# All three tiles of the next batch picked ahead of attention, with rows and chunk steps spread anew

**Trace summary.** How to read it: one execution, slowest core, us unless ns; L and a number is a source line. 1 busy time by engine, 2 the same in 40 slices (tenths; PEclk the granted TensorE clock), 3 DMA queues, 4 the chain that set the end, 5 groups by cost and what they waited for, 6 DMA issues and landing times.

```text
span 6924.6 us, 89815 instructions
## 1 busy us (share of the span) xinstructions
PE 5956.2 (86%) x25104; PEld 4156.7 (60%) x25104; DVE 3254.2 (47%) x14110; ACT 2045.4 (30%) x4406; POOL 4300.9 (62%) x4574
## 2 busy tenths in 40 slices
PE   3698998988898898889889898989889898987877
PEld 2566665565666656566656656665665666665533
DVE  6354452536445253645535364543526354450156
ACT  0132322423232332323233232323223232322332
POOL 2776757667575757757575775757576675757100
PEclk9885766768575676758576675857667685756667
DMA  1211212112121212212121221212121121212000
GB/s 38 78 52 45 55 39 55 46 49 53 42 53 40 55 41 53 53 43 53 41 55 40 55 53 43 53 40 55 40 55 48 47 53 43 53 40 54 14 21 12
DMA packets 165435, 321.93 MB, mean 46 GB/s; under 512 B 82140, under 2 KB 88884, under 8 KB 164718
## 3 DMA queue, kind: packets, MB, share of 16 engines
q0 software_dynamic: 144384, 295.20, 16.2%
q1 hardware_dynamic: 20158, 19.80, 1.0%
q10 hardware_dynamic: 304, 0.07, 0.0%
HBM read 310.17 MB, written 4.61 MB: 45 GB/s over the span
## 4 chain that ended last, share of the span: by engine, by line
PE 58%; DVE 23%; issue 8%; POOL 7%; ACT 3%; DMA 1%; DVEq 0%; ACTq 0%; POOLq 0%; SPq 0%
PE gath L601 9%; POOL store L420 7%; PE accu L470 7%; PE dense L460 6%; PE sims L640 5%; PE accu L646 5%; PE work L529 4%; PE work L633 3%; PE work L628 2%; DVE picks L1203 2%; DVE idxf L1207 2%; DVE picks L1212 2%; DVE ranks L1216 2%; PE dense L461 2%; PE sims L570 2%
## 5 line engine op out<-in xcount | busy, mean ns | idle before, releaser
L420 POOL DMA_INDIRECT store<-in,idx_now x4512 | 4284.2, 950 | 2026.0 <-issue 1359.2
L601 PEld LDWEIGHTS gath<-wbd,store 128*128 128x128 f32 (+1 forms) x9024 | 1631.5, 279 | 371.2 <-issue 250.7
L601 PE MATMUL gath<-wbd,store 128*128 128x8 f32 (+1 forms) x9024 | 1625.1, 320 | 179.0 <-DMA store<-in,idx_now 98.5
L470 PE MATMUL accu<-dense_w,store 128*128 128x375 f32 x2048 | 952.7, 551 | 1.8
L843 ACT ACTIVATE past<-dense,edge 128x375 bf16<-128x375 f32 x1024 | 589.3, 575 | 1021.2 <-PE dense L455 1015.7
L460 PE MATMUL dense<-parts_f,hot 128*128 128x375 bf16 x3072 | 776.3, 368 | 64.1 <-ACT dense_w L851 60.8
L460 PEld LDWEIGHTS dense<-parts_f,hot 128*128 128x128 bf16 x3072 | 286.4, 105 | 489.5 <-issue 409.1
L851 ACT ACTIVATE dense_w<-dense 128x375 f32<-128x375 f32 x1024 | 496.0, 484 | 277.4 <-PE dense L461 263.2
L470 PEld LDWEIGHTS accu<-dense_w,store 128*128 128x128 f32 x2048 | 422.3, 221 | 97.3 <-issue 48.8
L646 PEld LDWEIGHTS accu<-shared 125*125 125x125 f32 x1536 | 332.0, 328 | 152.8 <-issue 150.3
L455 PE MATMUL dense<-ranksT,hot 128*128 128x375 bf16 x1008 | 365.2, 362 | 58.2 <-ACT past L843 58.2
(11 more groups left out here) (268 smaller groups left out, 6624.7 us busy)
## 6 DMA issues: line engine op xcount, KB each, us to landing
store<-in,idx_now POOLq DMA_INDIRECT x4512
x_in<-in SPq DMA_DIRECT2D x16, 187.5 KB, 3.1
store<-in SPq DMA_DIRECT2D x1, 2048.0 KB, 8.3
queries_kept<-n3T SPq DMA_DIRECT2D x16, 93.8 KB, 2.4
h_saved<-h SPq DMA_DIRECT2D x16, 93.8 KB
store<-queries_kept SPq DMA_DIRECT2D x16, 93.8 KB, 2.3
store<-h_saved SPq DMA_DIRECT2D x16, 93.8 KB
out<-store SPq DMA_DIRECT2D x16, 93.8 KB
```

Source lines behind the costliest of these rows:

```text
L420: nc.gpsimd.indirect_dma_start(rows[0:slots, r * PER + i, :], None, kv_table, bass.IndirectOffsetOnAxis(ap=idx_now[0:slots, at:at + 1], ax ...
L470: last = mm(accu[:, 0, 0:S], table[:, h, c, :], dense_w[:, (i - 1) % 2, :], start=(c == 0), stop=(c == CHUNKS - 1))
L601: last = mm(gath[:, 0, at:at + 8], rows[0:slots, r * PER + i, :], wbd[0:slots, t * GATHERS + n, :], start=True, stop=True)
```

**Old kernel.**

| | us |
|---|---|
| median of 3 runs | 6939.57 (6936.24 to 6941.9) |
| the profiled execution's own time | 6926.42 |
| its span | 6924.6 |
| TensorE matmul busy | 5956.2 (86%) |
| VectorE busy | 3254.2 (47%) |
| ScalarE busy | 2045.4 (30%) |
| GpSimd busy | 4300.9 (62%) |
| mean granted TensorE clock | 0.692 |

**Reference program.**

```python
q = (x @ Wq_pk).reshape(b, n, P, HEADS, DIM_KEY).transpose(2, 0, 1, 3, 4)
sim = jnp.einsum('pbnhd,pkhd->pbnhk', q, pk_keys)
scores, idx = jax.lax.top_k(sim, PK_TOPK)
...
final_scores, pk_idx = jax.lax.top_k(score, FINAL_TOPK)
final_indices = jnp.take_along_axis(index, pk_idx, axis=-1)
final_scores = jax.nn.softmax(final_scores, axis=-1)
...
k = jnp.einsum('bnhk,bnhkd->bnhd', kv_scores, keys_table[ind])
v = jnp.einsum('bnhk,bnhkd->bnhd', kv_scores, values_table[ind])
...
attn = jax.nn.softmax(jnp.where(causal, jnp.einsum('bihd,bjhd->bhij', q, k), neg), axis=-1)
```

**Modification.** Round 2 of batch b+1 moves ahead of attention of b, to the other two. The groups of tile 0 (`take_first`) lose their place in round 2 and join the others, so `fill` now deals out 36 groups a batch, not 24. `dense_inputs` is cut into parts that are called inside the gradient. The weights of tiles 0 and 1 are spread (`spread_weights`) in the rounds, those of tile 2 inside the gradient's normalisation, each behind a new wait until the groups that read the old weights are done. The per-place counts (chunk steps, groups) are:

| place | before | after |
|---|---|---|
| rounds | 23, 6; 22, 6; round 2: 0, 12 and 1 | 15, 5 in each of three |
| dense inputs and gradient | 9, 5 | 9, 13 |
| preparation | 11, 6 | 11, 8 |

```diff
-FILL_TURN = ((0, 1), (0, 1))
-FILL_GRADIENT = ((3, 1), (1, 1), (0, 1), (3, 1), (1, 0), (1, 0))
-FILL_PREPARE = ((1, 1), (1, 0), (1, 1), (1, 0), (2, 1), (1, 1), (1, 0), (1, 1), (2, 1))
-FILL_PICKS = (((19, 5), (4, 1)), ((18, 5), (4, 1)))
-FILL_LAST = (45, 12)
+FILL_TURN = ((0, 3), (0, 2))
+FILL_GRADIENT = ((0, 2), (3, 2), (2, 1), (2, 1), (2, 2))
+FILL_PREPARE = ((1, 1), (1, 1), (1, 1), (1, 1), (2, 1), (1, 0), (1, 1), (1, 1), (2, 1))
+FILL_PICKS = (((12, 4), (3, 1)),) * NT
+FILL_LAST = (45, 15)
...
             def fill(b, steps, groups):
 
                 for i in range(max(steps, groups)):
                     if i < groups:
-                        take_group(b, 1 + at_group[0] // GROUPS, at_group[0] % GROUPS)
-                        at_group[0] = (at_group[0] + 1) % (2 * GROUPS)
+                        take_group(b, at_group[0] // GROUPS, at_group[0] % GROUPS)
+                        at_group[0] = (at_group[0] + 1) % (NT * GROUPS)
...
-                between()
+                if following:
+                    turn_ranks(b + 1)
+                    fill(b + 1, *FILL_TURN[0])
                 pe.wait_ge(s["ml_n"], b + 1)
-                picks_taken(turned_picks)
                 turned(sims[:, 1], s["nTm_mm"])
-                between()
+                if following:
+                    pair_scores(b + 1)
+                    fill(b + 1, *FILL_TURN[1])
                 pe.wait_ge(s["nTm_done"], b + 1)
...
                 last.then_inc(s["g_mm"], 1)
+                between()
...
             with nc.tensor.Fori(0, B - 1) as b:
                 prepare(b + 1, FILL_PREPARE)
-                for t in range(2):
+                for t in range(NT):
                     similarities(b + 1, t)
                     for f in FILL_PICKS[t]:
                         fill(b, *f)
                     turn_picks(b + 1, t)
-                attention(b, b * NT + (NT + 2))
-                similarities(b + 1, 2)
-                take_first(b + 1)
-                fill(b + 1, *FILL_TURN[0])
-                turn_picks(b + 1, 2)
-                dense_inputs(b + 1)
-                gradient(b, b * NT + 2 * NT, FILL_GRADIENT)
+                attention(b, b * NT + 2 * NT)
+                gradient(b, True)
...
             def spread_weights(b, t):
                 dve.wait_ge(s["wT_done"], b * NT + t + 1)
+                if not (isinstance(b, int) and b == 0):
+                    dve.wait_ge(s["freed"], b * (NT * GROUPS) + ((t + 1 - NT) * GROUPS + RING))
...
-            def gradient(b):
-                normalise(h2, b + 1, s["ml_stats"], s["ml_var"], s["ml_std"], s["ml_inv"], s["ml_n"])
+            def gradient(b, following):
+                normalise(h2, b + 1, s["ml_stats"], s["ml_var"], s["ml_std"], s["ml_inv"], s["ml_n"],
+                          (lambda: spread_weights(b + 1, 2)) if following else None)
+                if following:
+                    low_part(b + 1)
```

More of the change, by code:

```diff
@@ L57 @@
 FAR = 1024.0
-FILL_TURN = ((0, 1), (0, 1))
-FILL_GRADIENT = ((3, 1), (1, 1), (0, 1), (3, 1), (1, 0), (1, 0))
-FILL_PREPARE = ((1, 1), (1, 0), (1, 1), (1, 0), (2, 1), (1, 1), (1, 0), (1, 1), (2, 1))
-FILL_PICKS = (((19, 5), (4, 1)), ((18, 5), (4, 1)))
-FILL_LAST = (45, 12)
-assert all(sum(f[k] for f in FILL_TURN + FILL_GRADIENT + FILL_PREPARE + FILL_PICKS[0] + FILL_PICKS[1]) == (STEPS + 1, 2 * GROUPS)[k] for k in range(2))
+FILL_TURN = ((0, 3), (0, 2))
[3 more added lines that the diff above has]
+FILL_LAST = (45, 15)
+FILLS = FILL_TURN + FILL_GRADIENT + FILL_PREPARE + sum(FILL_PICKS, ())
+assert sum(f[0] for f in FILLS) == STEPS + 1 and sum(f[1] for f in FILLS) == NT * GROUPS
 HID, E = 256, 8
@@ L473, in dense_step, with turn_ranks @@
                         last.then_inc(s["acc_mm"], 1)
-            def dense_inputs(b):
+            def turn_ranks(b):
                 for h in range(HD):
@@ L480, in dense_inputs, with pair_scores @@
                 last.then_inc(s["rank_mm"], 1)
-                fill(b, *FILL_TURN[1])
+            def pair_scores(b):
                 pe.wait_ge(s["rank_done"], b + 1)
@@ L603, in take_group @@
                 last.then_inc(s["freed"], 1)
-            def take_first(b):
-                for g in range(GROUPS):
-                    take_group(b, 0, g)
             at_group = [0]
@@ L665, in attention @@
                 mix(H - 1).then_inc(s["o_mm"], 1)
-            def gradient(b, turned_picks, fills=()):
-                fills = iter(fills)
+            def gradient(b, following):
+                fills = iter(FILL_GRADIENT if following else ())
                 def between():
                     fill(b + 1, *next(fills, (0, 0)))
-                between()
+                if following:
+                    turn_ranks(b + 1)
+                    fill(b + 1, *FILL_TURN[0])
                 pe.wait_ge(s["ml_n"], b + 1)
-                picks_taken(turned_picks)
                 turned(sims[:, 1], s["nTm_mm"])
-                between()
+                if following:
+                    pair_scores(b + 1)
+                    fill(b + 1, *FILL_TURN[1])
                 pe.wait_ge(s["nTm_done"], b + 1)
@@ L764, in _ @@
             prepare(0)
-            for t in range(2):
+            for t in range(NT):
                 similarities(0, t)
                 turn_picks(0, t)
-            similarities(0, 2)
-            take_first(0)
+            turn_ranks(0)
             fill(0, *FILL_TURN[0])
-            turn_picks(0, 2)
-            dense_inputs(0)
+            pair_scores(0)
+            fill(0, *FILL_TURN[1])
             for f in FILL_GRADIENT:
@@ L792, in _ @@
             attention(B - 1, B * NT)
-            gradient(B - 1, B * NT)
+            gradient(B - 1, False)
             nc.tensor.sem_inc(s["y_bias"], 1)
@@ L855, in dense_step, with log_sums, keep_ranks, high_part @@
                     nc.scalar.copy(kvT[:, HG + h, :], accu[:, 0, 0:S]).then_inc(s["acc_done"], 1)
-            def dense_inputs(b):
+            def log_sums(b):
+                act.wait_ge(s["wgt_done"], b * NT + NT)
+                fn(zlog[:], zsum[:], ACT.Ln).then_inc(s["zlog_done"], 1)
+            def keep_ranks(b):
                 act.wait_ge(s["rank_mm"], b + 1)
                 nc.scalar.copy(ranksT[:], dense[:, :, 0:S]).then_inc(s["rank_done"], 1)
-                fill(b, *FILL_TURN[1])
-                act.wait_ge(s["wgt_done"], b * NT + NT)
-                fn(zlog[:], zsum[:], ACT.Ln).then_inc(s["zlog_done"], 1)
+            def high_part(b):
                 act.wait_ge(s["pair_mm"], b + 1)
                 nc.scalar.copy(parts[:, 0], dense[:, :, 0:S]).then_inc(s["part_hi"], 1)
+            def middle_part(b):
                 act.wait_ge(s["part_rem"], b + 1)
@@ L923, in keep_half @@
                                gath[:, 0, 0:quads * 24].rearrange("p (g m c) -> p m c g", m=3, c=8)[:, :, HG:HG + 2]).then_inc(s["kv_done"], 1)
-            def take_first(b):
-                keep_half(b, 0, 0)
-                keep_half(b, 0, 1)
             at_group = [0]
@@ L936, in fill @@
                         if at_group[0] % HALF_GROUPS == 0:
-                            t, half = 1 + (at_group[0] - 1) // GROUPS, (at_group[0] - 1) % GROUPS // HALF_GROUPS
+                            t, half = (at_group[0] - 1) // GROUPS, (at_group[0] - 1) % GROUPS // HALF_GROUPS
                             keep_half(b, t, half)
-                        at_group[0] %= 2 * GROUPS
+                        at_group[0] %= NT * GROUPS
                     if i < steps:
@@ L967, in attention, with gradient @@
                     nc.scalar.copy(pT[:, 1, :], dense[0:P, 0, 0:S]).then_inc(s["pT_done"], 1)
-            def gradient(b, fills=()):
-                fills = iter(fills)
+            def gradient(b, following):
+                fills = iter(FILL_GRADIENT if following else ())
                 def between():
                     fill(b + 1, *next(fills, (0, 0)))
+                if following:
+                    keep_ranks(b + 1)
+                    fill(b + 1, *FILL_TURN[0])
                 deviation(b + 1, s["ml_var"], s["ml_std"])
-                between()
                 act.wait_ge(s["nTm_mm"], b + 1)
@@ L979, in gradient @@
                 nc.scalar.copy(n3T[:], sims[0:D, 1, 0:S]).then_inc(s["nTm_done"], 1)
-                between()
+                if following:
+                    high_part(b + 1)
+                    fill(b + 1, *FILL_TURN[1])
+                    middle_part(b + 1)
                 act.wait_ge(s["x0_mm"], b + 1)
@@ L988, in gradient @@
                     fn(sg[:, l, :], z, ACT.Sigmoid, bias=mb_s[:, l:l + 1]).then_inc(s["sig_done"], 1)
+                if following:
+                    keep(b + 1)
                 between()
@@ L1031, in _ @@
             keep(0)
-            soften(0, 2)
+            log_sums(0)
             act.wait_ge(s["hot_in"], 16)
             nc.scalar.copy(hot[:].rearrange("p c d -> p (c d)"), table[:, 1].rearrange("p c d -> p (c d)")).then_inc(s["hot_done"], 1)
```

(33 more changed lines are left out.)

**Forecast.** Bound in turns: rounds by VectorE's serial steps, gradient and preparation mostly by TensorE. Per batch +28 - 12 - 4 = +12 us; over 15 batches 180 us, so 6940 + 180 = 7120 us, range 6930 to 7270.

**After the run.** The kernel now needs 4.9% more time.

| | before | after |
|---|---|---|
| median, us | 6939.98 (6935.98 to 6944.67, 8 runs) | 7278.1 (7266.24 to 7297.07, 8 runs) |
| ratio | | 1.0489, 95% interval 1.0476 to 1.0501 |
| span of the profiled execution, us | 6924.6 | 7272.5 |
| TensorE matmul busy | 5956.2 (86%) | 6014.9 (83%) |
| VectorE busy | 3254.2 (47%) | 3248.6 (45%) |

A forecast was written before the change was run, and what follows sets the result against it.

The forecast's parts named there:

- the rounds are VectorE's: Picking rounds: VectorE's serial steps set their length, about 58 us each, still so with 15 row groups instead of 25.
- 4 us off the rounds: Picking rounds: three of about 58 us replace 60.8, 58.1 and 59.5, some 4 us less per batch.
- idle time that takes in work: Gradient and preparation: idle TensorE time of 9.5 and 11.8 us can take in perhaps 12 us per batch.
- ten groups for 28 us: Gradient (eight groups) and preparation (two): at 2.8 us each, the ten moved groups add 28 us per batch.
- a gradient at full clock: Rival: gap-free gradient gets full clock early, fits in 55 us; time near 6880 us; faster by over 0.2% had chance 0.22.

**Why the prediction was right in direction and too small.**

**The cause.** The change took ten of the 36 row groups of a batch from the rounds of picking, where TensorE worked on them while VectorE's serial steps ran, and put eight into the gradient and two into preparation, where TensorE's own work sets the length once they are in (busy for 75.2 of 80.9 and 77.5 of 80.4 us). The rounds kept their length (177.2 us for three before, 176.5 after), while gradient and preparation grew by 18.5 and 4.6 us. That this is the cause, and not the new order of stages, was shown from both sides: with the ten groups back beneath the rounds, and the new order kept, the kernel took 6952.1 us, 1.0013 times the time of before; with the groups moved alone, in the old order, it took 7355.9 us, more than the change's 7278.1.

The forecast was 12 us a batch: 28 us for the ten moved groups, less 12 for idle time that takes them in, less 4 for shorter rounds. Over 15 batches that made 180 us, and so 7120 us in all, in a range of 6930 to 7270.

**Right: the rounds are VectorE's.** The prediction said that fewer groups would not shorten a round. With 42 to 47 us of TensorE's work in place of 50 to 60 the rounds still took 58 to 61 us, and with 24 us in the third round, when the groups were moved in the old order, it took 59.5 as before.

**Too large: 4 us off the rounds.** That came from one batch with a first round of 60.8 us. The mean of 14 batches was 59.3; the change brought it to 57.8, but the other two grew by 0.4 us each. The three together gave 0.7 us.

**Right in number, partly by luck: idle time that takes in work.** TensorE's idle time in gradient and preparation was to take in 12 us of the groups' work; it fell by 9.4 and 3.3 us, 12.7 together. But the groups alone do not account for that: when they were moved in the old order it fell by 7.5 us, and in the new order with the groups back in the rounds by 7.2 us, without them.

**Too small: ten groups for 28 us.** This is the step that failed. TensorE's busy time in the two stages grew by 27.9 + 8.0 = 35.9 us. In the means of the 14 batches the groups themselves are 24.9 + 5.0 = 29.9 us of it (3.0 each; 2.8 was forecast). The other 6.0 us, 3.0 in each stage, are the stages' own work and the chunk steps, unchanged in count: the granted clock of the gradient fell from 0.70 to 0.61 and that of preparation from 0.72 to 0.68, and the prediction had priced the groups alone, not the work beside them. In preparation this work fell back to its old cost when the ten groups went back to the rounds (57.5 to 54.0 us, against 54.5 before). In the gradient it did not: it took 36.7 us with the new order alone, at a clock of 0.63, and 37.4 with the groups moved alone, against 33.5 before, so there either half of the change is enough to raise it.

With the measured terms the sum is 35.9 - 12.7 - 0.7 + 0.2 (attention) = 22.7 us a batch in place of 12. Over 14 passes of the loop that is some 317 us; the rest of the fifteenth pass added 11 and the end, from its gradient on, 49, and the part ahead of the loop gave 29 back, the last two without a term in the forecast: 348 us of span, while the median rose by 338. The range ended at 7270 us, 8 us short.

**The rival that did not come: a gradient at full clock.** It needed the gradient, once filled without gaps, to get the full clock early and to hold 55 us. It had most of the gaps filled (busy for 76.4 of 82.2 us in one batch), but ran at half clock for the first 50 us.

**What the new order gave.** Nothing that can be seen in the time: with the groups back in the rounds it ends 0.13% behind the old order. Yet TensorE had less to do there, 343.5 us a batch in place of 354.6. The groups cost 86.1 us in place of 100.6; before, nearly 13 of them lay in a third round at a clock of 0.50 and cost 44.0 us. Waits took the gain back: TensorE's idle time rose from 44.0 to 56.3 us a batch, and in eight batches it waited 78.3 us for rows, against 1.5 us before. The third round took 65.4 us in the mean, 7.4 of them a wait for rows in one batch. GpSimd spends 0.95 us on a fetch and 0.30 us between two, which makes about 10 us for a group of eight. Whether the new order would win with its rows fetched sooner was not run.

The Trainium skill, "Perfetto Trace Analysis", section "Optimization Strategy", says that where the most-contended engine changes over time, interleaving those regimes can help. The runs agree: groups beneath VectorE's rounds were such an interleaving, and taking ten of them out cost 338 us, putting them back gave 326.

**What to carry to other kernels.**

Before filler work is moved, name for each stage the engine that sets its end: work beneath another engine's chain is free up to that chain's length, and taking it away shortens nothing, while the same work in a stage that its own engine fills costs its whole length. Equal shares per stage are not the aim; an engine that waits at the end of three stages out of six has room that another stage is paying for. When the granted clock falls with such a move, price also the work that shares the stage: here it was 6.0 of the 35.9 us by which TensorE's work in the two stages grew.

**What the hardware showed that was not expected.**

The granted clock fell under work, not only in idle time. With the steps of the gradient first, it was 1.00 in ten microseconds of chunk steps with two groups among them and then 0.61 and 0.50 in twenty microseconds in which TensorE was busy for 10.00 of 10.00 us, all but some 2.5 us of it with groups, whose products have eight columns behind a weight load of 128. In the kernel after the change the gradient starts behind attention at 0.50 and stays there (windows of 20 and 30 us):

```profile
1066.80:1086.80 20.00, 20.00 (x84) 16.86 (x84) 3.79 (x13) 3.61 (x5) 11.12 (x12) 0.50 0.14 36
1086.80:1116.80 30.00, 25.72 (x92) 18.69 (x92) 6.93 (x13) 7.04 (x13) 22.32 (x25) 0.50 0.22 62
```

By the profile TensorE is busy for the whole of the first 20 us, and it stays at 1.2 GHz, the lower of its two levels. The Trainium skill, "TensorE: Matmul & The Clock Gate", section "What's actually happening", says that the throttled state is the default and that activity releases it. The trace agrees only in part: the clock rose to 1.00 in chunk steps, but 20 us of matmul and weight-load records without a gap did not release it here, and 20 us of such records saw it fall. Why, no run here tells; the profile models the ends of products, so its busy time is not a measure of how full the engine is.
